# Cross-attention output with the tokens on the partitions, and inverse norms as GpSimd powers

### What is the reference?

```python
x = x + xattn(layernorm(x), ctx, ctx, ...)        # stage A: o = softmax(q k^T / sqrt(8)) v ; o @ Wo + bo
x = x + local_layers(layernorm(x), ...)           # two layers; q and k are divided by their norms:
#   q = q / max(|q|, 1e-12) * q_scale ; k likewise ; rotary ; softmax in windows ; o @ wo ; gated MLP
x = x + xattn_bias(layernorm(x), ctx, ctx, bias)  # stage C: softmax((q k^T + bias) / sqrt(8)) v ; @ w_out
x = x + bitlinear_mlp(layernorm(x), ...)          # rms norm, int8 activations, ternary weights
```

### Which lines change?

Cross output: `probsT` becomes the weights and `v_flat` the moving operand, so that the output of a tile lies token-major, 16 heads of 9 columns, the ninth a column of ones (loaded once, for stage A) that gives the row sum. The normalised output is transposed back on TensorE (`OT`, four tiles at a time) and copied to `oT` by ScalarE. The value projection of stage A writes only the heads that a chunk holds. Inverse norms: VectorE takes the maximum of the squared norm and the guard per tile, GpSimd raises it to the power -0.5, and the product with `rot_a` stays on VectorE, now waiting per tile. `ORDER` and `BANK_TURNS` are replaced on all engines; the number of filler matmuls stays at 130.

```diff
+CHUNK_HEADS = [(c * P // SK, (min((c + 1) * P, H * SK) - 1) // SK + 1) for c in range(FK)]
+PAIRS = [(h, c) for c, (first, end) in enumerate(CHUNK_HEADS) for h in range(first, end)]
+CHUNK_PAIRS = [(PAIRS.index((first, c)), PAIRS.index((end - 1, c)) + 1) for c, (first, end) in enumerate(CHUNK_HEADS)]
+OW = HD + 1
...
 # TensorE, value_units: value projection, turn, output
-                    for n, (a, b) in enumerate(CHUNKS):
-                        to = opens(it, "VF", n)
-                        for c in range(a, b):
-                            start = c * P % SK
-                            last = mm(to[:, tile(c - a)], keys_in[:, s, start:start + P], wv, start=True, stop=True)
+                    to = opens(it, "VF")
+                    for c, (first, end) in enumerate(CHUNK_HEADS):
+                        start, pairs = c * P % SK, CHUNK_PAIRS[c]
+                        last = mm(to[:, pairs[0] * HD:pairs[1] * HD], keys_in[:, s, start:start + P], wv[:, first * HD:end * HD], start=True, stop=True)
...
+                def turn(part):
+                    some = parts(it)[part]
+                    for t in some:
+                        pe.wait_ge(*ps.drained(it, "O", t))
+                    to = opens(it, "OT", part)
+                    for t in some:
+                        last = tr(to[:, tile(t - some[0])], o_out[:, t], ident)
+                    last.then_inc(ps.fill(it, "OT", part), 1)
...
-                    for part in range(2):
-                        of = flat_ones if part else v_flat[:, s]
-                        for i, grp, c, first, final in OUTPUT_STEPS:
-                            last = mm(to[32 * grp:32 * grp + 32, tile(part)], of[:, i], probsT[:, tile(c)],
-                                      start=first, stop=final, tile_position=(0, 32 * grp), skip_group_check=True)
+                    for c, (first, end) in enumerate(CHUNK_HEADS):
+                        pairs = CHUNK_PAIRS[c]
+                        last = mm(to[:, first * OW:end * OW], probsT[:, tile(c)], v_flat[:, s, pairs[0]:pairs[1]].rearrange("p n w -> p (n w)"),
+                                  start=(c == 0), stop=(c == FK - 1), skip_group_check=True)
...
 # ScalarE, value_units
+                    act.wait_ge(*ps.full(it, "OT", part))
+                    a(oT[:, cols], ps.bank(it, "OT", part)[:, 0:len(some) * P], ACT.Copy).then_inc(ps.empty(it, "OT", part), 1)
...
 # VectorE, value_units
-                    step(v.reciprocal(inv_sum, o[:, P:2 * P]))
-                    v.tensor_tensor(oT[:, tile(t)], o[:, 0:P], inv_sum, ALU.mult).then_inc(ps.empty(it, "O", t), 1)
+                    step(v.reciprocal(inv_sum, o[:, :, HD]))
+                    v.tensor_tensor(o_out[:, t].rearrange("p (h d) -> p h d", d=HD), o[:, :, 0:HD], inv_sum.unsqueeze(2).to_broadcast([P, H, HD]),
+                                    ALU.mult).then_inc(ps.empty(it, "O", t), 1)
...
 # VectorE, proj_units
-                    v.tensor_reduce(norm_sq[:, t * H:(t + 1) * H], squares.rearrange("p k (h d) -> p (k h) d", d=LD),
+                    v.tensor_reduce(norm_sq[:, t, :, 0], squares.rearrange("p k (h d) -> p (k h) d", d=LD),
                                     AX, ALU.add).then_inc(squares_used.sem, 1)
-                dve.wait_ge(*squares_used(it, TILES - 1))
-                rsqrt(inv_norm, *(newton[:, i] for i in range(3)), ALU.max, 1e-24)
+                    dve.wait_ge(*squares_used(it, t))
...
+                    v.tensor_reduce(guarded[:, t], norm_sq[:, t], AX, ALU.max).then_inc(norms_guarded.sem, 1)
...
                 for t in tiles:
+                    dve.wait_ge(*norms_inverted(it, t))
                     dve.wait_ge(*rot_added(it, t))
...
 # GpSimd, proj_units
                 for t in tiles:
+                    pool.wait_ge(*norms_guarded(it, t))
+                    g.tensor_tensor(inv_norm[:, t], guarded[:, t], minus_half, ALU.pow).then_inc(norms_inverted.sem, 1)
+                    yield
```

More of the change, by code:

```diff
@@ L26 @@
 MASKED = -1e30
-RSQRT_MAGIC = float(0x5F3759DF)
 ROUND = 1.5 * 2.0 ** 23
@@ L33 @@
 CHUNKS = [(0, 4), (4, 8), (8, FK)]
-PAIRS = [(g, c) for g in range(GROUPS) for c in range(g * GK // P, -(-(g + 1) * GK // P))]
-OUTPUT_STEPS = sorted(((i, g, c, c == g * GK // P, i + 1 == len(PAIRS) or PAIRS[i + 1][0] != g) for i, (g, c) in enumerate(PAIRS)),
-                      key=lambda s: (s[2] - s[1] * GK // P, s[1]))
+CHUNK_HEADS = [(c * P // SK, (min((c + 1) * P, H * SK) - 1) // SK + 1) for c in range(FK)]
+PAIRS = [(h, c) for c, (first, end) in enumerate(CHUNK_HEADS) for h in range(first, end)]
+CHUNK_PAIRS = [(PAIRS.index((first, c)), PAIRS.index((end - 1, c)) + 1) for c, (first, end) in enumerate(CHUNK_HEADS)]
+OW = HD + 1
 RING = 4
@@ L75, in value_groups @@
     if it.stage == "A":
-        yield from ([(("VF", n), 1)] for n in range(len(CHUNKS)))
+        yield [(("VF",), 1)]
     for t in range(TILES):
@@ L79, in value_groups @@
         if t == TILES // 2 and len(parts(it)) > 1:
+            yield [(("OT", 0), 1)]
+        yield [(("O", t), 1)]
+        if t == TILES // 2 and len(parts(it)) > 1:
             yield [(("Y", 0), 1)]
-        yield [(("O", t), 1)]
+    yield [(("OT", len(parts(it)) - 1), 1)]
     yield [(("Y", len(parts(it)) - 1), 1)]
@@ L132 @@
     "sync":
-        "L2 U2 Z1 U1 Z1 U2 L1 U20 L1 U2 L1 U1 Z1 U2 L1 Z1 U2 Z3 W1 Z1",
+        "Z4 L2 U4 L1 U8 L1 U16 L1 U4 L1 Z4 W1",
     "gpsimd":
[3 rows of a table removed]
[3 rows of a table added]
     "tensor":
[16 rows of a table removed]
-    "scalar":
[10 rows of a table removed]
-    "vector":
[11 rows of a table removed]
[10 rows of a table added]
+    "scalar":
[9 rows of a table added]
+    "vector":
[9 rows of a table added]
 }
 BANK_TURNS = (
[L182 to L189, removed]
+    "012345670132546666666666666666670132544670132567013013256471320564711205604760142573603607310473310047313014376124306571"
+    "265071423615074237664126450126326734520617532061246120467530146307521463504756032147503621475036275013627041365201743654"
+    "230541725341067210653726510236756754617023517042642673510426735104326753104444444425673100000004256731042516730425146275"
+    "146320752134526015703342615734261052736412507361450276134751602374510623571406335721421061345701263405213705261437205614"
+    "723054723054725630147265304172653401726534012753604516302452307425136074207405721035642156421576215470154371062543725041"
+    "672350417623041576025314760253140213021543021052121437261370526470005162374051600512374605125120357461222222222246120341"
+    "620416230000000547162305471623333333333333065427133333333065423706060666666666666666666666666666666542301765423017655555"
+    "555555555542000000000000000031765420"
 )
@@ L209, in bank_order @@
             yield from ((int(bank), *group) for bank, *group in next(streams[turn[0]]))
-WIDTHS = {"k_set": (D, 1, GH), "q_set": (D, 1), "v_set": (D, len(PAIRS) * GH * HD), "o_set": (D, 1, D),
+WIDTHS = {"k_set": (D, 1, GH), "q_set": (D, 1), "v_set": (D, len(PAIRS)), "o_set": (D, 1, D),
           "layer_set": (CH * D, 2 * HC * P, HC * D, 2 * HC, 2, D), "rot_set": (4 * TILES * LD, LAYERS * 4 * LD),
@@ L322, in build @@
         wq, bq_col = cut(q_set, WIDTHS["q_set"])
-        wv, flat_ones = cut(v_set, WIDTHS["v_set"])
+        wv, own_key = cut(v_set, WIDTHS["v_set"])
         wo, bv_col, bo_row = cut(o_set, WIDTHS["o_set"])
-        flat_ones = flat_ones.rearrange("p (c h) -> p c h", h=GH * HD)
         wqkv = sb("w_qkv", [P, LAYERS, 3 * INNER])
@@ L348, in build @@
         k_diag = sb("k_diag", [P, 2, GH, SK])
-        v_flat = sb("v_flat", [P, 2, len(PAIRS), GH * HD])
+        v_flat = sb("v_flat", [P, 2, len(PAIRS), OW])
         probs = sb("probs", [P, 2, FK * P])
@@ L353, in build @@
         oT = sb("oT", [P, S])
-        inv_sum = sb("inv_sum", [P, P])
+        inv_sum = sb("inv_sum", [P, H])
+        o_out = sb("o_out", [P, TILES, D])
         hidden = sb("hidden", [P, TILES, F])
@@ L372, in build @@
         rot_a = sb("rot_a", [P, TILES, 2 * INNER])
-        newton = sb("newton", [P, 3, TILES * 2 * LH])
-        inv_norm = sb("inv_norm", [P, TILES * 2 * LH])
+        norm_sq = sb("norm_sq", [P, TILES, 2 * LH, 2])
+        guarded = sb("guarded", [P, TILES, 2 * LH])
+        inv_norm = sb("inv_norm", [P, TILES, 2 * LH])
         v_win = sb("v_win", [P, NW, INNER])
@@ L395, in build @@
         root = {k: sb(f"root_{k}", [P, 3, TILES]) for k in "XZF"}
-        minus_half = sb("minus_half", [P, TILES])
+        minus_half = sb("minus_half", [P, 2 * LH])
         ones = oT_l[:, 0, 0:P]
@@ L409, in build @@
         ps = Banks(bank_order(), psum, [sem(f"filled{n}") for n in range(8)], [sem(f"emptied{n}") for n in range(8)])
-        ident_in, k_in, q_in, v_in, o_in = (sem(n) for n in ("ident_in", "k_in", "q_in", "v_in", "o_in"))
+        ident_in, k_in, q_in, v_in, o_in, ones_in = (sem(n) for n in ("ident_in", "k_in", "q_in", "v_in", "o_in", "ones_in"))
```

(140 more changed lines are left out.)

### Where does the old version spend its time?

One profiled execution on the slowest core, in us unless ns is written; L12 is line 12 of the kernel. 1 busy time (PEld: TensorE's weight loads), 2 busy tenths in 40 slices (PEclk: granted clock), 3 DMA queues, 4 the chain that ended last, 5 costly groups with the idle time before them and its releaser, 6 DMA issues.

```text
span 634.9 us, 16358 instructions
## 1 busy us (share of the span) xinstructions
PE 564.1 (89%) x6371; PEld 401.6 (63%) x6376; DVE 552.7 (87%) x1278; ACT 414.7 (65%) x1061; POOL 238.7 (38%) x154
## 2 busy tenths in 40 slices
PE   5979789999999997999998999798989998997745
PEld 3666455588667765757756767674576786675633
DVE  3999999998888879889799978999978769999887
ACT  1435426785797696596686697697769964924724
POOL 1010342441524165173372347407326625514221
PEclk9999979999999999999999999998999999997876
DMA  9700010000300110020020020003001020000000
GB/s 311 313 2 9 2 34 18 10 4 1 84 2 2 34 28 1 1 59 3 5 54 2 3 59 3 2 2 105 2 3 34 13 57 2 2 18 1 2 18 17
DMA packets 12813, 20.92 MB, mean 33 GB/s; under 512 B 1473, under 2 KB 7873, under 8 KB 12609
## 3 DMA queue, kind: packets, MB, share of 16 engines
q1 hardware_dynamic: 12304, 19.63, 10.4%
q10 hardware_dynamic: 432, 0.25, 0.2%
HBM read 11.49 MB, written 1.05 MB: 20 GB/s over the span
## 4 chain that ended last, share of the span: by engine, by line
PE 54%; DVE 32%; issue 6%; ACT 6%; POOL 1%; DMA 1%; another core or an unknown queue 0%; DVEq 0%; SPq 0%; ACTq 0%
PE ps L715 8%; PE ps L777 6%; PE ps L698 5%; PE ps L871 4%; PE ps L846 3%; PE ps L664 3%; PE ps L805 3%; PE ps L817 3%; PE ps L790 3%; DVE rot_a L1309 3%; PE ps L835 3%; ACT probs_l L990 2%; PE ps L824 2%; DVE newton L1300 2%; DVE rot_a L1296 2%
## 5 line engine op out<-in xcount | busy, mean ns | idle before, releaser
L990 ACT ACTIVATE probs_l<-ps,neg_max_l 128x128 f32<-128x128 f32 x256 | 90.9, 383 | 12.1 <-DVE neg_max_l L1317 10.7
L602 POOL TENSOR_TENSOR probs_l<-probs_l,row_sum_l 128x1024 f32<-128x1024 f32 x32 | 61.6, 1925 | 96.7 <-DVE row_sum_l L1325 96.7
L595 POOL TENSOR_TENSOR rot_a<-rot_a,rot_b 128x1024 f32<-128x1024 f32 x32 | 75.9, 2372 | 43.0 <-DVE rot_b L1297 42.5
L938 ACT ACTIVATE probsT<-ps 128x512 f32<-128x512 f32 (+1 forms) x96 | 47.6, 530 | 32.7 <-PE ps L698 32.3
L777 PE MATMUL ps<-w_qkv,hT_l 128*128 128x512 f32 x128 | 66.5, 613 | 2.1 <-DVE hT_l L1281 1.4
L927 ACT ACTIVATE probs<-probs 128x1232 f32<-128x1232 f32 x32 | 39.7, 1242 | 35.4 <-DVE probs L1163 19.1
L973 ACT ACTIVATE squares<-ps 128x512 f32<-128x512 f32 x64 | 38.5, 609 | 31.0 <-PE ps L777 16.5
L990 ACT ACTIVATION_READ_ACCUMULATOR probs_l<-ps,neg_max_l 128x1 f32 x256 | 57.0, 223 | 0.0
L698 PE MATMUL ps<-ident,probs 128*128 128x128 f32 x320 | 50.5, 287 | 5.7 <-ACT probs L927 5.5
L573 POOL TENSOR_TENSOR probs<-probs,neg_max 128x1232 f32<-128x1232 f32 x16 | 36.9, 2306 | 47.8 <-DVE neg_max L1173 47.8
L1296 DVE TENSOR_TENSOR rot_a<-ps,rot 128x512 f32<-128x512 f32 x64 | 43.7, 683 | 10.7 <-ACT squares L973 10.2
(11 more groups left out here) (156 smaller groups left out, 1376.0 us busy)
## 6 DMA issues: line engine op xcount, KB each, us to landing
v_win<-v_win SPq DMA_DIRECT2D x56, 128.0 KB, 2.4
bias_t<-score_bias SPq DMA_DIRECT2D x1, 2464.0 KB, 18.1
layer_w<-layer SPq DMA_DIRECT2D x2, 900.0 KB, 10.6
w_qkv<-wqkv SPq DMA_DIRECT2D x2, 768.0 KB, 9.3
x_res<-x SPq DMA_DIRECT2D x4, 256.0 KB, 6.3
v_flat<-value_tables SPq DMA_DIRECT2D x4, 208.0 KB, 3.0
probs_l<-rot SPq DMA_DIRECT2D x1, 768.0 KB, 6.5
out<-x_res SPq DMA_DIRECT2D x3, 256.0 KB, 2.3
```

The source lines that it names most:

```text
L595: g.tensor_tensor(rot_a[:, t], rot_a[:, t], rot_b[:, t % 2], ALU.add).then_inc(rot_added.sem, 1)
L602: g.tensor_tensor(w, w, row_sum_l[:, t].unsqueeze(2).to_broadcast([P, LH, P]), ALU.mult).then_inc(probs_ready.sem, 1)
L938: a(probsT[:, first * P:end * P], ps.bank(it, "PT", t, n)[:, 0:(end - first) * P], ACT.Copy).then_inc(ps.empty(it, "PT", t, n), 1)
L990: last = a(probs_l[:, t % 2, tile(hd)], ps.bank(it, "S", t, half)[:, tile(c)], ACT.Exp, bias=neg_max_l[:, t, hd:hd + 1], accum_out=row_sum ...
```

### How fast was the old version?

| | before |
|---|---|
| time, median of 3 runs | 641.41 us (639.14 to 643.1) |
| profiled execution, span | 634.9 us |
| TensorE (PE) busy | 564.1 us, 89% |
| VectorE (DVE) busy | 552.7 us, 87% |
| ScalarE (ACT) busy | 414.7 us, 65% |
| GpSimd (POOL) busy | 238.7 us, 38% |
| chain that ended last | PE 54%, DVE 32%, issue 6%, ACT 6%, POOL 1% |
| value projection of stage A, L677 | 11.8 us in 80 records |
| reciprocal of 128x8 on VectorE, L1325 | 196 ns each |

### What was predicted before the run?

The prediction took the kernel to be bound by TensorE and VectorE together. TensorE's 16 us plus 10 to 15 us of VectorE's saving gave about 27 us, from 641 to 614 us, range 594 to 634.

### Did it help?

Change in run time: +5.9%.

| | before | after |
|---|---|---|
| time, median of 4 runs | 640.27 us (639.02 to 643.1) | 678.71 us (677.07 to 680.21) |
| after / before | | 1.0589, 95% interval 1.0535 to 1.0644 |
| profiled execution, span | 634.9 us | 678.1 us |
| TensorE busy, mean granted clock | 564.1 us, 0.962 | 610.0 us, 0.907 |
| VectorE busy | 552.7 us | 505.3 us |

The change made the kernel 38 us slower. The work that it takes from VectorE did go, 47 us of it. TensorE, which was to get less work, is busy 46 us longer.

A forecast was written before the change was run, and what follows sets the result against it.

The forecast's parts named there:

- The step that failed: Cross output on TensorE: 72 ns a record with 128 weight columns, 1.44 us a tile, 16 us saved in all.
- The upper bound: Cross output on TensorE: a full 128x128x128 record takes 112 ns, which bounds a tile at 2.2 us from above.
- the transposes of the output back: TensorE: the 32 new transposes cost some 4 us.
- The slower way that the prediction named: Short matmuls cost full records, 8 us more on TensorE; powers queue, a few us in each of eight items: 655 us; 0.06.
- The power: Inverse norms on GpSimd: 32 powers of about 1 us or more, in its idle time mostly.
- VectorE's saving: Reciprocal 24 us, Newton steps 27 us, less 5 us for maxima: net about 45 us, a third of VectorE's savings counts.
- The value projection: TensorE: shrinks from 128 columns to as few as 16, worth about 4 us.

### Why was the prediction wrong?

**The main cause** of the 38 us is the token-major output (the probabilities as weights): with the output alone put back, in the new order and with the norms on GpSimd, the kernel took 649.4 us in place of 678.7, so it stands for 29 us. It slows TensorE in two ways, by the price of its weight loads and by a lower clock. In the old order the output alone cost more, 54 us (696.7 us against 643.1), for one placement of its new units. The 29 us hold for the new order, which is not neutral itself: with all the old work it took 678.7 us, 40 us over the old order, and the norms on GpSimd won 29 of them back. The prediction's sum had no term for the order.

**The step that failed** is the price of a token-major matmul: 36 ns for a record with 64 weight columns was doubled to 72 ns for 128, which made 1.44 us a tile and 16 us of saving. Measured were 2.14 to 2.4 us a tile at full clock, 107 to 120 ns a record, against 1.9 us before: 8 to 16 us more over 32 tiles. The price is that of the load of 128 weight columns and, up to 81 streamed columns, does not depend on these: with three times as many columns in each record, 54 or 81, a tile took 2.17 to 2.41 us. The 36 ns row was no price of 64 columns alone: those matmuls go in two column strips, and the old output in four, so that records lie beside each other in time. The weight loads before (busy us, mean ns, then the idle time ahead of them):

```profile
L715 PEld LDWEIGHTS ps<-probsT,v_set_w 128*32 128x32 f32 x832 | 36.9, 113 | 0.4
L835 PEld LDWEIGHTS ps<-probsT_l,v_win 128*64 128x64 f32 x1024 | 32.7, 138 | 15.8 <-issue 8.2 <-ACT probsT_l L1004 6.8 <-ACT gelu_g L1024 0.8
...
L846 PEld LDWEIGHTS ps<-layer_w,oT_l 128*128 128x128 f32 x256 | 29.2, 192 | 1.3 <-issue 1.3
```

The 1024 loads of 64 columns add up to 141 us in 32.7 us of busy time, some four beside each other; the 256 full loads add up to 49 us in 29.2, fewer than two. From 128 to 64 to 32 columns the mean load goes from 192 to 138 to 113 ns, while the rate per record goes from 112 to 36 to 37 ns: the narrow records were cheap by their overlap more than by their width. The upper bound that the prediction worked out, 112 ns a record or 2.2 us a tile from full matmuls, was near the answer.

The Trainium skill has this price, on the page "TensorE: Matmul & The Clock Gate", section "LDWEIGHTS (loading the stationary operand)": a weight load takes its columns divided by 1.2 in nanoseconds, however many rows it has, by which the estimate for 128 is 107 ns. The trace agrees at full clock in its quickest tiles, 2.14 us for 20 records, 107 ns each; at half clock it shows 4.43 us for 20, 221 ns each, and there the measurement decides.

**A fall of the clock was not in the prediction**, which priced every tile at full clock. TensorE ran at half clock for 126 us after, for 48 us before, and for 48 us again with the output alone put back (each time worked out from the mean granted clock and the span, with 2.4 and 1.2 GHz as the two levels). Rows of TensorE in the same ten microseconds (window, its length, busy us, granted clock, DMA share, GB/s), first before:

```profile
40.00:50.00 10.00, 8.31 (x64) 1.00 0.01 2
```

and after:

```profile
30.00:40.00 10.00, 9.15 (x57) 0.68 0.00 0
40.00:50.00 10.00, 9.26 (x44) 0.50 0.01 2
```

What TensorE did there, after (start, length, line, records, and in brackets the idle time before):

```profile
36.74 2.12 PE L707 MATMUL ps<-ident,probs 128*128 128x128 f32 x10
39.59 4.42 PE L722 MATMUL ps<-v_flat,probsT 128*128 128x18 f32 x20 [0.74 <-ACT probsT L958]
43.85 2.37 PE L707 MATMUL ps<-ident,probs 128*128 128x128 f32 x10
46.96 4.43 PE L722 MATMUL ps<-v_flat,probsT 128*128 128x18 f32 x20 [0.74 <-ACT probsT L958]
```

It was busy by its records, 9.26 of 10 us, with transposes and token-major tiles in turn and short waits between, and it had half the clock. That the thin records are part of it is shown by the run that streamed their columns three times: nothing else was changed, more was computed, the time at half clock fell from 126 to 71 us and the kernel's time from 678.7 to 661.0 us. So some 17 of the 29 us came by way of the clock; for the other 11 or 12 us there are the longer loads at full clock, the transposes of the output back (6.5 us of TensorE where some 4 were taken) and what the clock still lacked, 0.946 against 0.963. How these share them is not shown. In stage A the copies left slow tiles of 4.48 us, so what else keeps the clock down there stays open.

The Trainium skill, page "Trainium Kernel Development and Optimization", section "Performance Expectations", calls matmul busy time a bad metric for how close a kernel is to its roofline, the highest rate that it could reach, since matmuls are pipelined. In this trace too, busy time does not measure the work: it rose by 46 us with fewer matmul records, 5380 in place of 6371.

**The slower way that the prediction named** had the first half right, a short matmul costs a full record; it priced this at 8 us and did not see the clock. Its second half, powers that queue ahead of the scaling, holds in the old order: with the norms alone on GpSimd there, the kernel took 652.6 and 657.9 us against 643.1 and GpSimd was 15% of the chain. How 641, 8 and a few microseconds in each of eight items make its 655 us, it does not say; 641 and 8 leave 6 us. The power is 2.9 us, not about 1 us. In the new order it does not hold: there the norms on GpSimd are worth 28 or 29 us, with either output.

**VectorE's saving** was sized well, 47 us against about 45, but a third of it was to count. Norms and new order together, without the token-major output, took 649.4 us against 639.1 before, so against the old order no gain is seen, though within the new order the norms gain 28 or 29 us. VectorE's work got shorter and it waited instead: ahead of the reciprocal 39.2 us for the token-major tiles, 16.0 us for the old output in the new order, 3.6 us before the change. **The value projection** was to save 4 us of TensorE and saved 0.5, as its loads remained.

The 10 us that are left between 649.4 and 639.1 belong to the norms, the order and the narrower value projection together. No run splits them further.

### What carries over to other kernels?

Before turning a matmul round, count its weight loads and their columns, not only the columns that it streams: a full-width f32 load cost 107 to 120 ns here at full clock, with 18 to 81 columns streamed under it, and narrow column strips that load beside each other were cheaper with 2.6 times the records. Read the granted clock beside the busy share in every stretch that a change makes thinner; a stretch can be 93% busy and run at half speed. And compare a change of work only together with an order of work that fits it: the same norms cost 10 to 15 us in one order and saved 28 or 29 in the other.

### What did the runs show of the hardware?

- Streaming three times the columns through the same weights took no more time in a tile (2.17 to 2.41 us against 2.14 to 2.4 at full clock) and made the kernel 17.7 us faster, with a mean clock of 0.946 in place of 0.907.
- The weight loads slow down with TensorE's clock: 20 of them in 2.14 us at full clock, 4.43 us at half.
- A power on GpSimd took about 1.0 us for 4 columns and 2.9 us for 16, longer than its sum of two 128x1024 tiles at 2.4 us.
